# First key block of the first attention in 16-bit halves, turned by transfers and by TensorE

### What is the reference?

```python
q = jnp.einsum('qdh,bcd->bhcq', Q, x) * sq
k = jnp.einsum('qdh,bcd->bhcq', K, x) * sq
v = jnp.einsum('vdh,bcd->bhcv', V, x) * sv
att = jnp.einsum('bhcq,bhCq->bhcC', q, k) / d_query
att = jnp.where(causal, att, -jnp.inf)
p = jax.nn.softmax(att, axis=-1)
y = jnp.einsum('bhcC,bhCv->bhcv', p, v)
z = jnp.einsum('dvh,bhcv->bcd', W, y) * (math.sqrt(d_embed / d_value) / num_heads)
```

### Which lines change?

The first block of 128 keys of both heads is handled in 16-bit halves. For the first head, VectorE splits the four query blocks of normalised probabilities into high and low halves (`parts_high`, `parts_low`), and SyncE starts two transposing transfers that write them turned into `firstT[0]`. For the second head, TensorE turns the block in float32 as before; ScalarE copies the high half out of PSUM and VectorE subtracts the low half (`first_turned_low`). VectorE also splits the values of the first key block (`values_low`). `weigh_values` takes the key blocks 1 to 3 first, in float32, then the first block as three 16-bit products a head, in two ranges of queries. The probabilities of the first head lie in one tile with equal distances, and the waits follow the new counts.

```diff
+        spread = sb("prob0", [P, self.SPREAD * (NB - 1) + SEQ])
+        self.prob = [[spread[:, i * self.SPREAD:i * self.SPREAD + (i + 1) * P] for i in range(NB)],
+                     [sb(f"prob1_{i}", [P, (i + 1) * P])[:, :] for i in range(NB)]]
+        self.first_keys = spread[:, 0:NB * self.SPREAD].rearrange("p (i k) -> p i k", i=NB)[:, :, 0:P]
+        self.parts = [sb(f"parts_{n}", [P, NB, P], F16) for n in ("hi", "lo")]
+        self.firstT = [[sb(f"firstT{j}_{n}", [P, SEQ], F16) for n in ("hi", "lo")] for j in range(2)]
...
+    def banks_of(self, j):
+
+        return range(1 - j, len(self.TURNS))
...
     def weigh_values(self, pe, unit):
         u = unit.number
-        pe.wait_ge(self.pT_copied, 6 * u + 6)
+        pe.wait_ge(self.pT_copied, self.turns_before(2 * u + 2))
         pe.wait_ge(self.val_copied, u + 1)
 
         wait(pe, self.z_added, u)
-        for kb in range(NB):
+        for kb in range(1, NB):
             for j in range(2):
-                mm = pe.matmul(self.mix_bank[j * DQ:(j + 1) * DQ, kb * P:SEQ], self.val[:, kb, j * DQ:(j + 1) * DQ],
-                               self.probT[j][kb][:, :], start=kb == 0, stop=kb == NB - 1)
+                pe.matmul(self.mix_bank[j * DQ:(j + 1) * DQ, kb * P:SEQ], self.val[:, kb, j * DQ:(j + 1) * DQ],
+                          self.probT[j][kb][:, :], start=kb == 1, stop=False)
+
+        pe.wait_ge(self.val_lo_done, u + 1)
+        pe.wait_ge(self.first_lo_done, u + 1)
+        pe.wait_ge(self.parts_turned, 2 * 16 * (u + 1))
+        for at in (slice(0, P), slice(P, SEQ)):
+            for n, (v, p) in enumerate(HALVES):
+                for j in range(2):
+                    mm = pe.matmul(self.mix_bank[j * DQ:(j + 1) * DQ, at], self.first_val[v][:, j * DQ:(j + 1) * DQ],
+                                   self.firstT[j][p][:, at], start=False, stop=at.start > 0 and n == 2)
         mm.then_inc(self.y_ready, 1)
...
-            for k in range(len(self.TURNS)):
+            for k in self.banks_of(0):
                 self.turn(pe, unit, 0, k)
...
+    def parts_high(self, dve, unit):
+        u = unit.number
+        dve.wait_ge(self.prob_ready, 2 * u + 1)
+
+        wait(dve, self.parts_turned, 2 * 16 * u)
+        dve.tensor_copy(self.parts[0][:, :, :], self.first_keys).then_inc(self.part_hi_done, 1)
+
+    def parts_low(self, dve, unit):
+        u = unit.number
+        hi, lo = (t[:, :, :] for t in self.parts)
+        dve.wait_ge(self.part_hi_done, u + 1)
+        dve.tensor_tensor(lo, self.first_keys, hi, ALU.subtract).then_inc(self.part_lo_done, 1)
+
+    def values_low(self, dve, unit):
+        hi, lo = (t[:, :] for t in self.first_val)
+        dve.wait_ge(self.val_copied, unit.number + 1)
+        dve.tensor_copy(hi, self.val[:, 0, :]).then_inc(self.val_hi_done, 1)
+        dve.wait_ge(self.val_hi_done, unit.number + 1)
+        dve.tensor_tensor(lo, self.val[:, 0, :], hi, ALU.subtract).then_inc(self.val_lo_done, 1)
+
+    def first_turned_low(self, dve, unit):
+        dve.wait_ge(self.pT_copied, self.nth_turn(2 * unit.number + 1, 0))
+        dve.tensor_tensor(self.firstT[1][1][:, :], self.pT_bank[0], self.firstT[1][0][:, :], ALU.subtract
+                          ).then_inc(self.first_lo_done, 1)
...
             self.c.beside.vector(dve, u, 0)
             self.invert(dve, unit, 0)
+            if exists(unit - 1):
+                self.values_low(dve, unit - 1)
             self.c.beside.vector(dve, u, 1)
+            if exists(unit - 1):
+                self.first_turned_low(dve, unit - 1)
             self.maxima(dve, unit, 1)
             self.c.beside.vector(dve, u, 2)
             if exists(unit + 1):
                 self.qk_low(dve, unit + 1, 1)
+            self.parts_high(dve, unit)
             self.c.beside.vector(dve, u, 3)
             self.invert(dve, unit, 1)
+            self.parts_low(dve, unit)
...
+    def turn_parts(self, sp, u):
+
+        wait(sp, self.y_ready, u)
+        for n, done in enumerate((self.part_hi_done, self.part_lo_done)):
+            sp.wait_ge(done, u + 1)
+            sp.dma_start_transpose(self.firstT[0][n][:, :].rearrange("p (i q) -> p i q", i=NB),
+                                   self.parts[n][:, :, :].rearrange("p i k -> p (i k)")
+                                   ).then_inc(self.parts_turned, 16)
...
             for u in range(UNITS):
                 at0.move(sp, u)
                 w.load_later(sp, u)
+                if u > 0:
+                    at0.turn_parts(sp, u - 1)
+            at0.turn_parts(sp, UNITS - 1)
```

More of the change, by code:

```diff
@@ L139, in build @@
         c.qT = [sb(f"qT{b}", [P, NG, SEQ], F16) for b in range(BATCH)]
+        c.normed = [sb(f"normed{b}", [P, NB, D]) for b in range(BATCH)]
         c.norm0 = Norm(nc, c, ctx, "norm0", (5, 7))
@@ L206, in _ @@
             w.wait_constants(pe)
-            pe.wait_ge(at0.pT_copied, 3 * 2 * UNITS)
+            pe.wait_ge(at0.pT_copied, at0.turns_before(2 * UNITS))
+            pe.wait_ge(at0.first_lo_done, UNITS)
             at1.tensor_maxima(pe, 0, 2)
@@ L275, in _ @@
             at0.add(dve, at0.last - 1)
+            at0.values_low(dve, at0.last)
+            at0.first_turned_low(dve, at0.last)
             at1.vector_maxima(dve, range(0, 4))
@@ L584, in __init__ @@
             sb(n, [P, NT]) for n in ("means", "var", "rstd", "t0", "t1"))
-        self.normed = [sb(f"normed{b}", [P, NB, D]) for b in range(BATCH)]
+        self.normed = c.normed
         self.bank = [c.banks(n) for n in banks]
@@ L738 @@
     MOVES = 4
+    SPREAD = 3 * P
     def __init__(self, nc, c, ctx, memory):
@@ L751, in __init__ @@
         self.key = [sb(f"key{j}", [P, 2, SEQ], F16) for j in range(2)]
-        self.prob = [[sb(f"prob{j}_{i}", [P, (i + 1) * P]) for i in range(NB)] for j in range(2)]
-        self.probT = [[sb(f"probT{j}_{k}", [P, SEQ - k * P]) for k in range(NB)] for j in range(2)]
+        spread = sb("prob0", [P, self.SPREAD * (NB - 1) + SEQ])
[4 more added lines that the diff above has]
+        self.firstT = [[sb(f"firstT{j}_{n}", [P, SEQ], F16) for n in ("hi", "lo")] for j in range(2)]
+        self.probT = [[None] + [sb(f"probT{j}_{k}", [P, SEQ - k * P]) for k in range(1, NB)] for j in range(2)]
         self.neg_max, self.total, self.inv_total = (
@@ L756, in __init__ @@
         self.val = sb("val", [P, NB, 2 * DQ])
+        self.first_val = [sb(f"first_val_{n}", [P, 2 * DQ], F16) for n in ("hi", "lo")]
         self.yT = [sb(f"yT_{n}", [P, SEQ], F16) for n in ("hi", "lo")]
@@ L771, in __init__, with turns_before, nth_turn @@
         self.last_prob_ready = sem("last_prob_ready")
+        self.part_hi_done, self.part_lo_done, self.parts_turned = map(
+            sem, ("part_hi_done", "part_lo_done", "parts_turned"))
+        self.first_lo_done, self.val_hi_done, self.val_lo_done = map(sem, ("first_lo_done", "val_hi_done", "val_lo_done"))
         self.first_ready, self.first_hi, self.first_lo = map(sem, ("first_ready", "first_hi", "first_lo"))
         self.moved = [sem(f"moved{j}") for j in range(2)]
+    def banks_of(self, j):
+        return range(1 - j, len(self.TURNS))
+    def turns_before(self, g):
+        return 5 * (g // 2) + (2 if g % 2 else 0)
+    def nth_turn(self, g, k):
+        return self.turns_before(g) + k - (1 - g % 2) + 1
     def qk_bank(self, unit, j):
@@ L854, in turn @@
             pe.wait_ge(self.prob_ready, g + 1)
-        wait(pe, self.pT_copied, 3 * (g - 1) + k + 1)
+        if k == 0:
+            wait(pe, self.first_lo_done, unit.number)
+        elif g > 0:
+            pe.wait_ge(self.pT_copied, self.nth_turn(g - 1, k))
         if bank is self.pT_bank[2]:
@@ L904, in tensor_units @@
             if exists(unit - 1):
-                for k in range(len(self.TURNS)):
+                for k in self.banks_of(1):
                     self.turn(pe, unit - 1, 1, k)
@@ L949, in exponentials @@
         g = 2 * unit.number + j
-        wait(act, self.pT_ready, 3 * (g - 1))
+        if g > 1:
+            act.wait_ge(self.pT_ready, self.turns_before(g - 1))
+        if j == 0:
+            wait(act, self.part_lo_done, unit.number)
         act.wait_ge(self.max_done, 3 * g + k + 1)
         for i in self.SHARE[k]:
-            op = act.activation(self.prob[j][i][:, :], self.place[i], ACT.Exp, bias=self.neg_max[j][:, i:i + 1],
+            op = act.activation(self.prob[j][i], self.place[i], ACT.Exp, bias=self.neg_max[j][:, i:i + 1],
                                 scale=-1.0, accum_out=self.total[j][:, i:i + 1])
@@ L962, in copy_turned @@
         wait(act, self.y_ready, u)
-        act.wait_ge(self.pT_ready, 3 * (2 * u + j) + k + 1)
+        act.wait_ge(self.pT_ready, self.nth_turn(2 * u + j, k))
         for kb, at in keys:
-            op = act.activation(self.probT[j][kb][:, :], bank[:, at:at + SEQ - kb * P], ACT.Copy)
+            out = self.probT[j][kb] if kb else self.firstT[j][0]
+            op = act.activation(out[:, :], bank[:, at:at + SEQ - kb * P], ACT.Copy)
         op.then_inc(self.pT_copied, 1)
```

(4 more changed lines are left out.)

### What did one profiled run look like?

How to read it: one execution, slowest core, us unless ns; L and a number is a source line. 1 busy time by engine, 2 the same in 40 slices (tenths; PEclk the granted TensorE clock), 3 DMA queues, 4 the chain that set the end, 5 groups by cost and what they waited for, 6 DMA issues and landing times.

```text
span 378.7 us, 8262 instructions; the slowest of 8 cores (374.9 to 378.7 us)
## 1 busy us (share of the span) xinstructions
PE 354.6 (94%) x2828; PEld 201.7 (53%) x2828; DVE 262.7 (69%) x736; ACT 271.1 (72%) x622; POOL 207.1 (55%) x316
## 2 busy tenths in 40 slices
PE   7979999999999999998977999979999999999995
PEld 7446666656667666665544342312334236666663
DVE  3887665766665866666598979867998416666665
ACT  2579989989897999998645766655675765565562
POOL 5588878888898585687460537120000005656551
PEclk9999999999999999999999999998999999999999
DMA  3845654465554453334000002100101000001000
GB/s 77 264 98 124 161 137 114 120 113 121 102 104 103 92 106 86 67 77 81 2 2 0 2 14 57 42 16 14 29 16 29 16 0 3 2 0 29 2 1 29
DMA packets 26138, 23.20 MB, mean 61 GB/s; under 512 B 13680, under 2 KB 20080, under 8 KB 26096
## 3 DMA queue, kind: packets, MB, share of 16 engines
q1 hardware_dynamic: 25952, 22.40, 26.6%
q10 hardware_dynamic: 144, 0.26, 0.3%
HBM read 7.71 MB, written 0.52 MB: 22 GB/s over the span
## 4 chain that ended last, share of the span: by engine, by line
PE 67%; DVE 18%; ACT 6%; issue 3%; DMA 3%; POOL 1%; DVEq 0%; ACTq 0%
PE psum L1139 11%; PE psum L875 8%; PE psum L1665 7%; PE psum L1635 6%; DVE at_neg_max L1866 6%; PE psum L844 6%; PE psum L1150 5%; PE psum L863 5%; PE psum L810 5%; PE psum L1652 4%; DVE psum L1038 4%; ACT at_prob L954 3%; PE psum L824 3%; DMA at_qmT<-packed_max 2%; DVE at_halves L1026 2%
## 5 line engine op out<-in xcount | busy, mean ns | idle before, releaser
L1866 DVE TENSOR_REDUCE at_neg_max<-psum 128x1 f32<-128x512 f32 x128 | 83.1, 684 | 15.5 <-PE psum L1635 15.2
L1819 ACT ACTIVATE at_probT<-psum 128x1024 f32<-128x1024 f32 x64 | 63.0, 1022 | 32.6 <-PE psum L1652 32.4
L1038 DVE CUSTOM_DVE_ANT_0 psum<-psum,causal 128x512 f32<-128x512 f32 (+3 forms) x128 | 58.9, 522 | 31.9 <-PE psum L844 31.9
L1052 POOL TENSOR_SCALAR at_prob<-at_prob,at_inv_total 128x128 f32<-128x128 f32 (+1 forms) x124 | 63.6, 531 | 28.8 <-DVE at_inv_total L1045 28.8
L954 ACT ACTIVATE at_prob<-psum,at_neg_max 128x512 f32<-128x512 f32 (+3 forms) x128 | 66.9, 547 | 11.4 <-DVE at_neg_max L1038 11.4
L1206 POOL TENSOR_TENSOR hidden_lo<-product,hidden_hi 128x512 f16<-128x512 f32 x33 | 37.6, 1158 | 38.1 <-ACT hidden_hi L1195 37.9
L1635 PE MATMUL psum<-keys,qT 128*128 128x512 f16 x128 | 45.7, 388 | 5.6 <-DVE at_neg_max L1866 3.8
L965 ACT ACTIVATE at_probT<-psum 128x512 f32<-128x512 f32 (+3 forms) x128 | 45.7, 455 | 0.5
L863 PE MATMUL psum<-ident,at_prob 128*128 128x128 f32 x320 | 41.2, 276 | 1.9 <-POOL at_prob L1052 1.9
L844 PE MATMUL psum<-at_key,at_query 128*128 128x128 f16 (+7 forms) x256 | 40.8, 299 | 0.3 <-ACT at_prob L954 0.2
L1652 PE MATMUL psum<-at_qmT,keys 128*128 128x512 f16 x128 | 37.8, 380 | 2.7 <-DMA at_qmT<-packed_max 2.3
(11 more groups left out here) (241 smaller groups left out, 770.3 us busy)
## 6 DMA issues: line engine op xcount, KB each, us to landing
at_key<-at_halves SPq DMA_DIRECT2D x60, 128.0 KB, 2.4
at_query<-at_halves SPq DMA_DIRECT2D x60, 64.0 KB, 2.1
loaded_moe<-in_moe SPq DMA_DIRECT2D x4, 512.0 KB, 4.4
loaded_moe_down<-in_moe_down SPq DMA_DIRECT2D x2, 512.0 KB, 5.9
keys<-in_keys SPq DMA_DIRECT2D x4, 256.0 KB, 5.0
loaded_qk<-in_qk SPq DMA_DIRECT2D x3, 256.0 KB, 9.2
loaded_v<-in_v SPq DMA_DIRECT2D x1, 512.0 KB, 4.9
loaded_w<-in_w SPq DMA_DIRECT2D x1, 512.0 KB, 9.1
```

The costliest lines, as they stand in the source:

```text
L1038: op = dve.tensor_tensor_reduce(out=self.place[i], in0=self.place[i], in1=mask, scale=-1.0, scalar=-MASKED, op0=ALU.add, op1=ALU.min, accu ...
L1052: op = eng.tensor_scalar(prob, prob, self.inv_total[j][:, i:i + 1], 1.0, ALU.mult, ALU.mult)
L1819: act.activation(self.probT[group % 2][:, s, 2 * half:2 * half + 2, :].rearrange("p k t -> p (k t)"), self.s_bank[half], ACT.Exp, scale=RO ...
L1866: dve.tensor_reduce(self.neg_max[group % 2][:, t, s:s + 1], self.max_bank[n % 2], AX_X, ALU.max, negate=True).then_inc(self.max_done, 1)
```

### What were the times without the change?

| | |
|---|---|
| time, median of 3 (range) | 379.81 us (378.83 to 380.71) |
| profiled execution: its time, its span | 380.62 us, 378.7 us |
| TensorE (PE) busy | 354.6 us, 94% |
| VectorE (DVE) busy | 262.7 us, 69% |
| ScalarE (ACT) busy | 271.1 us, 72% |
| GpSimd (POOL) busy | 207.1 us, 55% |
| chain that ended last, by engine | PE 67%, DVE 18%, ACT 6%, issue 3%, DMA 3% |

### What happened to the run time?

Slower: a run takes 2.8% more time than it did.

The changed kernel takes 390.82 us (median of 4 runs, 390.38 to 391.16) against 379.46 us, 1.0284 times as long (95% interval 1.0257 to 1.0311): slower by about 11 us.

A forecast was written before the change was run, and what follows sets the result against it. The prediction took a ring through TensorE and VectorE as the bound: about 0.5 us more a unit, 7 us over 15 units, counted as 6 us after absorption, giving 386 us, range 376 to 394 us.

The forecast's parts named there:

- the sum: Whole kernel: about 0.5 us more a unit, 7 us over 15 units, counted as 6 us after some absorption.
- the ring: First attention's units: work circling through TensorE and VectorE sets their length; predicted to grow by about 0.5 us a unit.
- TensorE's relief: Fewer transposes and cheaper first-block products: about 0.7 us a unit, some 10 us if TensorE alone set the ring.
- the step on which the forecast stood: VectorE's five new operations a unit, 2.5 us, nearly all ahead of y's subtraction, would delay the value projection.
- The idle times: VectorE's idle gaps ahead of y's low-half subtraction: 0.49, 0.71 and 0.37 us, taking up 1.57 us of new work.
- y's low half: VectorE's subtraction before the value projection: predicted to end 1.0 us later, at 108.6 instead of 107.6 us.
- the strongest way to a faster kernel: Conversions between SBUF tiles at half the charge, swallowed by VectorE's waits: about 373 us; chance of faster 0.18.
- the transposing transfers should land in time: SyncE's transfers: those of this size took 2.5 us, with half a unit between the low half and its use.
- units that have extra products on TensorE between scores and weighing: Units predicted to absorb some of the 7 us growth, so that 6 us were counted.
- The charge for a conversion: VectorE's new operations: up to 0.69 us for each of three 512-column ones, 0.25 us for each of two 128-column ones.

### Why was the prediction right, and which step missed?

The prediction was 386 us with a range of 376 to 394 us, and slower by over half a per cent with a chance of 0.70. The kernel took 390.82 us, slower by 11.4 us where the sum had 6. The direction came out by the mechanism that was forecast; the size was about half of what was measured, and the time lies inside the range because that is 18 us wide.

A plain unit below is one of the sixteen pairs of heads without extra products on TensorE between scores and weighing; the 13 units are the third to the fifteenth.

**Main cause.** VectorE's five new conversions a unit lie in the ring that sets a unit's length: from the first head's maxima through its exponentials to the reciprocal of its sums, from there over VectorE's work for both heads to the low half of y, and on to TensorE's value projection and the next scores. Put alone on the old kernel, with no transfer and no change on TensorE, the conversions brought 390.98 us, 10.3 us or 2.7% over the old kernel beside it, where the whole change costs 2.8%; TensorE's relief gives back 1.8 us of it and the transfers cost some 2. That was the step on which the forecast stood, and its mechanism held: the conversions were charged 2.5 us a unit, and VectorE's busy time in a plain unit rose from 6.54 to 9.20 us, by 2.66. The idle times ahead of the second maxima, of the reciprocal and of y's low half, 1.57 us in all, were used up as forecast, and the value projection then waited for VectorE, 1.29 us in this unit. The forecast let y's low half end 1.0 us later in the unit; it ended 1.16 us later, 9.35 instead of 8.19 us behind the first maxima.

**TensorE's relief** was forecast as 0.7 us a unit, though its own terms give 0.8 (0.5 + 0.95 - 0.65), and as worth nothing while VectorE sets the ring. It is 0.6 to 0.7 us: weighing takes 2.11 instead of 2.31 to 2.38 us, turning 0.81 instead of 1.24. With the conversions in place and the transfers left out the kernel took 389.19 us with the relief and 390.98 without it, so the relief is worth 1.8 us over the whole kernel, 0.4 of it in the 13 units. Without conversions and transfers it is worth more: 376.67 us, 1.1% faster than before. That is short of the 373 us named as the strongest way to a faster kernel, since ScalarE's exponentials and the high half of y set a ring of 9.5 us next, where it had been 9.85.

**The step that failed** is "the transposing transfers should land in time", with 2.5 us to landing. The high halves took 3.8 us (median) and the low halves 2.8. They land in time in most units, but not in the second, where they are issued behind six loads and stand ahead of the next unit's queries and keys. That unit took 12.60 us instead of 10.24, and 11.27 with the transfers left out, so 1.3 of its 2.4 us are theirs; the other 1.0 us came with VectorE's conversions. Another place that the forecast left out is the start of the second layer: TensorE waited 2.16 us there for turned queries, which were issued behind the last transposing transfer, and did not wait for them before. The two costs do not add up. With the conversions left out and the transfers kept, the second unit took 15.77 us and the kernel 384.89, some 8 us more than without either. TensorE idled for 3.31 us in that unit and then ran at half its full clock (a granted clock of 0.50) for over 5 us. With the conversions in place the transfers cost only some 2 us (390.82 against 389.19); that the slower ring gives them more time is the likely reason, which no run here tested.

**Terms sized wrong.** The ring was to grow by 0.5 us in a plain unit, with 1 us of the sum absorbed by units that have extra products on TensorE between scores and weighing. The seven plain units of the 13 grew by 0.83 us on average (5.8 us in all, from the starts of the maxima), the six others by 0.21 (1.3 us); the one with the down projection even fell from 11.97 to 11.49 us. So a plain unit costs more, and the others absorb more, than was charged; together they give 7.1 us where 6 were forecast for all units.

The charge for a conversion was one figure, 0.69 us for 512 columns, and an estimate of 0.25 for 128, for which no row of the old kernel stood; the narrow ones took 0.20 and 0.29 us. The two wide ones between SBUF tiles (the high and the low half of the first head's probabilities) took anything from 1.07 to 2.07 us together, and the plain units go with them. Where they took 1.15 to 1.19 us, the unit grew by 0.27 to 0.39 us (three units); where GpSimd split the experts' weights beside them and they took 2.06 or 2.07 us, it grew by 0.86 (two units). The other two plain units grew by 1.25 us, with the norms' statistics on VectorE in the ring, and by 1.87. In the last one the granted clock fell to 0.51 behind a wait of 1.89 us. In the kernel without transfers it fell only in the unit after, and this unit took 10.67 us there instead of 11.43. That these collisions are the cause of the difference between units is read from the durations; no run took GpSimd's work away.

**Still open** is whether the conversions could stand elsewhere in VectorE's order at a lower price. With the probabilities' low half behind y's, 13 units took 4.3 us less but the kernel only 1.5, since ScalarE and the later transfers set the next limits; with four of them moved it took 407.35 us, as the split of the values met GpSimd.

### What carries over to other kernels?

Read the waits of each engine in the ring before moving work from a full engine to one that is busy 69% of the time: what counts is the idle time ahead of the step that others wait for, here 1.57 us against 2.7 us of new work. Look also at what runs beside the new work: the same two conversions took 1.15 us in one unit and 2.07 us next to GpSimd in another. When work can be left out of one side, run both sides alone: here TensorE's part alone gained 1.1% and the conversions that it needs cost 2.7%, but together they cost 2.3% and not 1.6. Put a new transfer into a queue's program order with an eye on what stands ahead of and behind it there, not only on its own time to landing.

### What did the runs show of the hardware?

VectorE's conversions from SBUF to SBUF stretch beside GpSimd. In the changed kernel the 512-wide split (min, median, max ns) took

```profile
L1094 DVE CAST at_parts_hi<-at_prob x16: 409/787/1195, 23.6 to 187.4; 128x512 f16<-128x512 f32 x16
```

It took 0.41 and 0.42 us where GpSimd had nothing under way, and 1.2 us beside this pair:

```profile
88.77 1.20 DVE L1094 CAST at_parts_hi<-at_prob 128x512 f16<-128x512 f32 x1
```

```profile
88.41 1.27 POOL L1459 TENSOR_TENSOR act_gate<-act_gate 128x512 f32<-128x512 f32 x1
89.65 0.79 POOL L468 TENSOR_SCALAR moe_hi<-loaded_moe 128x512 f16<-128x512 f32 x1
```

The split began 0.36 us behind the first of these and ended 0.3 us behind its end; the second took 0.79 us, where GpSimd's like operation on 512 columns took 0.62. GpSimd pays elsewhere too: its 128-wide division by the sums took 600 ns on average from 60 to 160 us, against 371 before, 601 with the conversions alone on the old kernel, and 371 with neither conversions nor transfers. Subtractions that read PSUM and one SBUF tile stayed at 0.68 to 0.69 us in all 16 units. In the kernel with the operations moved, a 128-wide subtraction of two SBUF tiles took 1.39 us beside a GpSimd product of 1.27 us, against a mean of 0.29 us in the changed kernel.

The Trainium skill says in "SBUF — State Buffer", section "Who interferes with whom", that a VectorE instruction with two SBUF inputs contends with a GpSimd instruction that reads SBUF, that one in a two-port mode, which a cast can enter, contends with GpSimd as well, and that whoever issues first has the shared ports for the whole instruction. These durations agree with it: the split that began behind GpSimd's product ended behind it, and took 1.20 us instead of 0.41.

TensorE's granted clock fell to 0.50 or 0.51, its lower level (1.2 GHz), behind some waits: from 35.5 to 41 us behind 3.31 us idle in the kernel with transfers and no conversions, and from 179.4 to 182.7 us behind 1.89 us idle in the changed kernel. The length of one wait does not settle it: the kernel without transfers kept a granted clock of 1.00 behind a wait of 1.90 us in that unit, and fell to 0.69 and 0.64 (means of 190 to 192 and 192 to 195 us) behind the next, of 2.55 us.

A transposing transfer of 128x512 16-bit numbers held SyncE's queue for 1.22 and 1.26 us an issue (medians of the high and the low half) where plain ones mostly took 0.45 to 0.60 us, and the high halves landed 2.4 to 5.4 us after it.
